# Attention by masked fp32 strip scores, without stacks in DRAM, in the order that the first token half needs

## The edit

K and Q stay in fp32 in SBUF. K is written twice, once with the even and once with the odd heads' rows set to zero (`krows`, by a mask on the row in the evacuation); a score matmul takes a strip of 32 rows, which holds two heads, of the masked K and of Q, in fp32. The splits, the stores, the read-backs and `projf` of this attention go; those of layer 1 stay. The weights are loaded by two queues, biases and mask come as contiguous rows and are transposed on TensorE, the first experts' weights are issued at the start, and eight bf16 matmuls stand ahead of TensorE's work. The plan first does what the first half needs; `project` 4 to 7 and `v_project` 2 and 3 come after its attention, the second half's groups 4 and 5 stand between the steps of the delta's normalisation, and within a group the head transposes and the normalisation come a group later than before. GpSimd's context splits wait for the first two expert units.

```diff
-TURNS = [("ctx", 0, 0), ("ctx", 0, 1), ("w", 0), ("w", 1), ("x", 0, 0), ("x", 0, 1), ("ctx", 1, 0), ("ctx", 1, 1),
-         ("w", 2), ("x", 1, 0), ("x", 1, 1), ("w", 3)]
+TURNS = [("ctx", 0, 0), ("ctx", 0, 1), ("w", 0), ("w", 1), ("x", 0, 0), ("x", 0, 1), ("w", 2), ("w", 3),
+         ("ctx", 1, 0), ("ctx", 1, 1), ("x", 1, 0), ("x", 1, 1)]
+TURN_BANK = (0, 1, 2, 3, 0, 1, 4, 5, 4, 5, 4, 5)
+PROJECT_BANK = (4, 5, 6, 7, 4, 5, 4, 5)
 W_NAMES = ("Wk", "Wq", "Wv", "Wo")
-XT_BANK = (2, 4, 4, 4)
+XT_BANK = (4, 4, 4, 4)
 ...
-    return 2 * (u % 2) if u < 16 else 4
+    return 2 * (u % 2) if u < 24 else 4
 ...
-    plan = st("ln_in", 0) + st("turn", 0, 1, 2) + st("ln_out", 0) + st("project", 0) + st("turn", 3, 4, 5)
-    plan += st("project", 1) + st("ln_in", 1) + st("turn", 6, 7, 8) + st("ln_out", 1) + st("tanh")
-    plan += st("v_project", 0, 1) + st("turn", 9, 10, 11) + st("project", 2, 3)
+    plan = st("key_masks") + st("ln_in", 0) + st("turn", 0, 1, 2) + st("bias_turn") + st("project", 0) + st("turn", 3)
+    plan += st("ln_out", 0) + st("project", 2) + st("turn", 4, 5) + st("mask_turn") + st("project", 1)
     def attention(g, first=0):
         late = [[], [], [], []]
         if g - 2 >= first:
-            late[0] = st("normalise", g - 2)
-            late[1] = st("turn2", g - 2)
-            late[2] = st("turn2_copy", g - 2)
+            late[0] = st("turn1", g - 2)
+            late[1] = st("normalise", g - 2)
+            late[3] = st("turn2", g - 2) + st("turn2_copy", g - 2)
         if g - 1 >= first:
             late[1] = late[1] + st("values", g - 1)
-            late[2] = late[2] + st("values_copy", g - 1)
-            late[3] = st("turn1", g - 1)
-        return [late[0] + st("score", 4 * g)] + [st("score", 4 * g + j) + late[j] for j in range(1, 4)]
+            late[2] = st("values_copy", g - 1)
+        return [st("score", 4 * g + j) + late[j] for j in range(4)]
     def attention_end(g):
         w = g // 2
-        return [st("normalise", g - 1) + st("turn2", g - 1) + st("values", g), st("turn2_copy", g - 1) + st("values_copy", g),
-                st("wo", w - 1) + st("turn1", g), st("normalise", g), st("turn2", g), st("turn2_copy", g), st("wo", w)]
-    plan += weave(attention(0), st("project", 4, 5)) + weave(attention(1), st("project", 6, 7) + st("v_project", 2, 3))
-    plan += flat(attention(2)) + flat(attention(3))
-    plan += flat(weave(attention_end(3), [[x] for x in st("score", 16, 17)], keep=True))
-    second = [[x] for x in st("score", 18, 19)] + attention(5, 4) + attention(6, 4)
-    plan += flat(weave([[x] for x in st("delta_in", 0) + st("delta_out", 0) + st("ln_in", 2) + st("ln_out", 2)],
-                       second[:4], keep=True))
+        return [st("turn1", g - 1) + st("values", g), st("normalise", g - 1) + st("values_copy", g),
+                st("turn2", g - 1) + st("turn2_copy", g - 1) + st("turn1", g), st("normalise", g) + st("wo", w - 1),
+                st("turn2", g) + st("turn2_copy", g), st("wo", w)]
+    first = attention(0)
+    plan += flat(first[:2]) + st("project", 3) + st("turn", 6, 7) + st("ln_in", 1) + flat(first[2:]) + st("v_project", 0)
+    plan += st("ln_out", 1) + flat(attention(1)) + st("v_project", 1) + st("tanh")
+    plan += weave(attention(2), st("turn", 8, 9)) + weave(attention(3), st("turn", 10, 11))
+    end = attention_end(3)
+    plan += end[0] + end[1] + st("project", 4) + end[2] + st("project", 5) + end[3] + end[4] + st("project", 6) + end[5]
+    second = [st("project", 7) + st("v_project", 2, 3)] + attention(4, 4) + attention(5, 4) + attention(6, 4)
+    second = [second[q] + second[q + 1] for q in (0, 2, 4, 6)] + second[8:]
+    plan += st("delta_in", 0) + second[0] + st("delta_out", 0) + second[1] + second[2] + st("ln_in", 2) + second[3] + st("ln_out", 2)
     plan += st("xt", 0) + second[4] + st("route", 0)
 ...
-        projf = silu_sb
 ...
+        krows = krep[:, :, :, :].rearrange("p a h t -> p (a h t)").bitcast(F32).rearrange("p (a c t) -> p a c t", a=2, c=KC)
+        qrows = qrep[:, :, :, :].rearrange("p a h t -> p (a h t)").bitcast(F32)[:, 0:KC * NT * P].rearrange("p (c t) -> p c t", c=KC)
 ...
+        def load_weight(eng, w):
+            eng.dma_start(wraw[:, w, :, :], rows(a["L0_xattn_" + W_NAMES[w]])).then_inc(s[f"w_loaded{w}"], 16)
 ...
+        def score_probs(u):
+            g, jj = u // 4, u % 4
+            heads = probs[:, g % 2, :, :].rearrange("p (r a) t -> p a r t", a=2)
+            return heads[:, jj % 2, 2 * (jj // 2):2 * (jj // 2) + 2, :]
 ...
-            for w in range(4):
-                sp.dma_start(wraw[:, w, :, :], rows(a["L0_xattn_" + W_NAMES[w]])).then_inc(s[f"w_loaded{w}"], 16)
-                if w == 1:
-                    load_ctx(1)
-                if w == 0:
-                    for j, bb in enumerate(("bk", "bq")):
-                        sp.dma_start(bqk[:, j, :], a["L0_xattn_" + bb].rearrange("(c p) -> p c", p=P),
-                                     allow_slow_non_contiguous=True).then_inc(s["qkb_loaded"], 16)
+            load_weight(sp, 0)
+            load_weight(sp, 2)
+            load_ctx(1)
+            sp.dma_start(bv[:, :], a["L0_xattn_bv"].partition_broadcast(P)).then_inc(s["bv_loaded"], 16)
 ...
-            def project(u):
-                pair, which, signal = u // 2, (1, 0)[u % 2], ("k_stored", "q_stored")[u % 2]
-                sp.wait_ge(s["split_done"], u + 1)
-                if pair:
-                    sp.wait_ge(s[signal], 16 * pair)
-                sp.dma_start(part_dram[which, pair].rearrange("a p t -> p a t"), parts[:, u % 4, :, :]).then_inc(s[signal], 16)
-                if u % 2 == 1 and pair < 2:
-                    stack_pair(pair)
-            def stack_pair(pair):
-                sp.wait_ge(s["k_stored"], 16 * (pair + 1))
-                stack_load(sp, krep, pair % 2, 1, pair, K_TERM, s[f"k_stacked{pair}"])
-                sp.wait_ge(s["q_stored"], 16 * (pair + 1))
-                stack_load(sp, qrep, pair % 2, 0, pair, Q_TERM, s[f"q_stacked{pair}"])
-            def score(u):
-                if u in (8, 16):
-                    sp.wait_ge(s["scores_done"], u)
-                    stack_pair(u // 8 + 1)
-                if u == 8:
-                    for k in range(WR):
-                        load_expert(k, (0, 1, 2))
-                    load_mx(0), load_mx(1)
+            def first_experts():
+                for k in range(WR):
+                    load_expert(k, (0, 1, 2))
+                load_mx(0), load_mx(1)
 ...
+            for j, bb in enumerate(("bk", "bq")):
+                gp.dma_start(bias_rows[KC * j:KC * j + KC, :], a["L0_xattn_" + bb].rearrange("(c p) -> c p", p=P)).then_inc(s["qkb_loaded"], 16)
+            gp.dma_start(mask_i, a["mask_BxS2_ik0"].rearrange("b (k p) -> (b k) p", p=P)).then_inc(s["mask_loaded"], 16)
 ...
-            gp.wait_ge(s["split_done"], 8)
+            gp.wait_ge(s["evacuated"], len(TURNS))
+            gp.wait_ge(s["a_done"], 2)
             for u in range(4):
                 n, c = u // 2, u % 2
-                src, rest = ctxT[:, c, HALF * n:HALF * n + HALF], silu_sb[:, 0, :]
-                if u == 0:
-                    gp.wait_ge(s["k_stored"], 64)
-                    gp.wait_ge(s["q_stored"], 64)
+                src, rest = ctxT[:, c, HALF * n:HALF * n + HALF], mt1
 ...
+            def warm_up():
+                pe.wait_ge(s["idb_made"], 1)
+                for _ in range(8):
+                    pe.matmul(bank[:, 6, :].rearrange("p (q t) -> p q t", q=4), identb[:, :],
+                              identb[:, :].unsqueeze(1).broadcast_to([P, 4, P]), start=True, stop=True)
+            def bias_turn(_):
+                pe.wait_ge(s["qkb_loaded"], 32)
+                claim(7, "bias_placed", 3)
+                pe.transpose(bank[:, 7, 0:2 * KC], bias_rows, identf[0:2 * KC, 0:2 * KC]).then_inc(s["small_turned"], 1)
 ...
-                pe.wait_ge(s["evacuated"], (3, 8, 6, 11)[2 * kind + n])
-                claim(4 + u % 2, "proj_high", u + 1)
+                pe.wait_ge(s["evacuated"], turned_by(("w", kind), *((("ctx", "x")[kind], n, k) for k in range(KC))))
+                bk = PROJECT_BANK[u]
+                claim(bk, *((f"query_rows{n}", c + 1) if kind else (f"key_rows{c}", 2 * n + 2)))
 ...
-                pe.wait_ge(s[f"k_stacked{g // 2}"], 128)
-                pe.wait_ge(s[f"q_stacked{g // 2}"], 128)
-                slot = (g // 2) % 2
-                for hh in range(2):
-                    claim(bk + hh, "exp_done", u + 1)
-                    j = 2 * jj + hh
-                    for kc in range(2):
-                        m = pe.matmul(bank[:, bk + hh, S * kc:S * kc + S],
-                                      krep[:, slot, j, col + P * kc:col + P * kc + P], qrep[:, slot, j, col:col + S],
-                                      start=True, stop=True)
+                pe.wait_ge(s[f"key_rows{c}"], 2 * n + 2)
+                pe.wait_ge(s[f"query_rows{n}"], c + 1)
```

(135 more changed lines are left out.)

77 lines of the change are left out of this document (33 added, 44 removed).

## The computation

```python
H, NH, HD = 256, 16, 16
def proj(x, W, b, L):
    y = x @ W.T + b
    return y.reshape(B, L, NH, HD).transpose(0, 2, 1, 3)
q = _nan_clean(proj(hs, Wq, bq, S))          # S = 256 queries of each of B = 4 batches
k = _nan_clean(proj(at, Wk, bk, T))          # T = 256 keys, from the context
v = _nan_clean(proj(at, Wv, bv, T))
scores = jnp.einsum('bhsd,bhtd->bhst', q, k) / scale
scores = jnp.clip(scores, -50.0, 50.0)
attend = (attention_mask.astype(jnp.float32) > 0.5)[:, None, None, :]
scores = jnp.where(attend, scores, -10000.0)
scores = jnp.clip(scores, -50.0, 50.0)
probs = jax.nn.softmax(scores, axis=-1)
ctx = jnp.einsum('bhst,bhtd->bhsd', probs, v)
delta = _nan_clean(ctx @ Wo.T + bo)          # then scaled, normalised, gated, added to x
...
output = _expert_ffn(x, Ws1, Wsg, Ws2)       # layer 0: a shared and 7 routed experts
...                                          # layer 1: gated cells on the context, then a block-quantised FFN
```

## The kernel as it stood

| what | value |
|---|---|
| median of 3 runs | 512.23 us (510.86 to 516.92) |
| profiled execution, its own time | 515.3 us |
| its span in the trace | 513.2 us |
| mean granted TensorE clock | 0.877 |
| TensorE matmul busy | 367.6 us (72%) |
| VectorE busy | 360.7 us (70%) |
| ScalarE busy | 191.5 us (37%) |
| GpSimd busy | 154.5 us (30%) |
| chain that ended last, by engine | PE 36%, DVE 33%, issue 14%, ACT 7%, DMA 6%, POOL 3% |

### Profiler output for the unedited kernel

The page is one execution under the profiler, slowest core; times in us unless marked ns, Lnnn a source line. Parts: engine busy times, 40 slices in busy tenths (PEclk is TensorE's granted clock), DMA queues, the critical chain, the costliest instruction groups (busy, mean ns, idle before and its releaser), DMA issues.

```text
span 513.2 us, 6734 instructions
## 1 busy us (share of the span) xinstructions
PE 367.6 (72%) x2188; PEld 248.2 (48%) x2192; DVE 360.7 (70%) x875; ACT 191.5 (37%) x336; POOL 154.5 (30%) x150
## 2 busy tenths in 40 slices
PE   4773866628998869796985878787685478751665
PEld 2442443414565658684853656565463236531333
DVE  3173786295663497978788666765998687689895
ACT  2332752232541412251334446453202658722331
POOL 5068038200002544444632541213501220030230
PEclk9997997856999988998998899998987759977686
DMA  8499999950110221330398491355100193000001
GB/s 203 126 131 161 131 205 227 294 82 0 42 36 26 63 82 42 100 104 1 111 201 184 81 187 40 67 98 84 21 0 1 52 136 40 2 1 0 20 11 51
DMA packets 47009, 44.20 MB, mean 86 GB/s; under 512 B 6304, under 2 KB 45952, under 8 KB 46976
## 3 DMA queue, kind: packets, MB, share of 16 engines
q1 hardware_dynamic: 44768, 40.53, 40.1%
q0 software_dynamic: 1152, 2.20, 1.8%
q10 hardware_dynamic: 1056, 1.05, 0.7%
HBM read 36.43 MB, written 7.34 MB: 85 GB/s over the span
## 4 chain that ended last, share of the span: by engine, by line
PE 36%; DVE 33%; issue 14%; ACT 7%; DMA 6%; POOL 3%; SPq 2%; DVEq 0%; ACTq 0%; POOLq 0%
PE bank L849 10%; PE bank L875 5%; PE bank L777 4%; DVE probs L1274 3%; DMA probs<-in_L_xattn_Wq 3%; PE bank L949 2%; PE bank L985 2%; DVE mxraw L1562 2%; DVE tok L1233 2%; DVE mam L1404 2%; PE bank L734 2%; DVE probs L1489 2%; DMA krep<-part_dram 1%; PE bank L897 1%; PE bank L761 1%
## 5 line engine op out<-in xcount | busy, mean ns | idle before, releaser
L875 PE MATMUL bank<-wexp,wT 128*128 128x256 f32 x192 | 55.4, 415 | 9.4 <-DVE x L1396 9.3
L1274 DVE TENSOR_SCALAR probs<-probs,hi 128x512 f32<-128x512 f32 x64 | 33.7, 580 | 31.5 <-ACT probs L1046 31.5
L849 PE MATMUL bank<-tok_r,probs_r 128*128 128x512 f32 x104 | 46.8, 450 | 9.6 <-DVE wT L1385 6.8
L1098 ACT ACTIVATE silu_sb<-bank 128x512 f32<-128x512 f32 x32 | 19.1, 597 | 85.6 <-PE bank L849 85.6
L660 POOL TENSOR_TENSOR wexp_r<-wexp,probs_r 128x1024 fp32r<-128x1024 f32 x13 | 31.3, 2405 | 57.3 <-ACT probs_r L1057 57.2
L1046 ACT ACTIVATE probs<-bank 128x1024 f32<-128x1024 f32 x32 | 32.3, 1027 | 41.9 <-PE bank L761 41.9
L585 POOL TENSOR_TENSOR mx_grid<-parts,bl 128x1024 bf16<-128x1024 fp8e4 x9 | 17.2, 1908 | 95.2 <-DVE parts L1565 95.2
L875 PEld LDWEIGHTS bank<-wexp,wT 128*128 128x128 f32 x192 | 37.6, 206 | 16.7 <-issue 11.8
L849 PE MATMUL bank<-tok_r,wexp_r 128*128 128x512 f32 x104 | 41.8, 402 | 0.0
L1489 DVE SCALAR_TENSOR_TENSOR probs<-bank,dexp 128x384 f32<-128x384 f32 x48 | 26.5, 556 | 21.7 <-PE bank L935 15.9
L570 POOL TENSOR_TENSOR mxraw<-mxraw,mx_grid 128x512 f32<-128x512 f32 x12 | 15.3, 1275 | 62.2 <-DVE mx_grid L1430 62.2
(11 more groups left out here) (256 smaller groups left out, 923.3 us busy)
## 6 DMA issues: line engine op xcount, KB each, us to landing
krep<-part_dram SPq DMA_DIRECT2D x64, 128.0 KB, 6.3
qrep<-part_dram SPq DMA_DIRECT2D x64, 128.0 KB, 7.3
wexp<-in_L_ffn_W SPq DMA_DIRECT2D x28, 256.0 KB, 4.4
part_dram<-parts SPq DMA_DIRECT2D x12, 384.0 KB, 3.2
wexp<-in_L_ffn_Wg SPq DMA_DIRECT2D x14, 256.0 KB, 4.6
part_dram<-parts POOLq DMA_DIRECT2D x4, 384.0 KB, 7.4
x<-in_x ACTq DMA_DIRECT2D x2, 512.0 KB, 9.2
ctx<-in_ctx SPq DMA_DIRECT2D x2, 512.0 KB, 9.4
```

Source lines behind the costliest of these rows:

```text
L849: mm = pe.matmul(bank[:, bk, :], lhs, rhs, start=(kk == 0 and q == 0), stop=(kk == KC - 1 and q == len(terms) - 1))
L875: mm = pe.matmul(bank[:, 2 + pair, D * t:D * t + D], hid[k % 2][m][:, col:col + P], wexp[:, k % WR, 2, m, :], start=(m == 0), stop=(m == 1))
L1098: act.activation(silu_sb[:, w % 2, :], bank[:, 0, :], ACT.Silu if direct else ACT.Tanh, scale=1.0 if direct else 0.5).then_inc(s["sigmoid_ ...
L1274: ins = v.tensor_scalar(w, w, hi[:, 2 * b + kc:2 * b + kc + 1], EM50, ALU.min, ALU.max)
```

## Measured

The kernel now needs 3.6% less time.

The changed kernel took 496.47 us (median of 4 runs, 495.67 to 497.24) against 514.58 us for the kernel before (510.86 to 517.65) in the same comparison: a ratio of 0.9637, with a 95% interval of 0.9586 to 0.9689. It is faster by 18.1 us; the profiled executions have spans of 513.2 and 494.6 us, 18.6 us apart.

A forecast was written before the change was run, and what follows sets the result against it. Where the change acts, a chain of dependent steps, not an engine, was taken to bound the kernel. The terms, 26 + 5 - 5 - 5 - 3, gave 18 to 22 us gained, taken as 22: 490 us, range 474 to 504.

The forecast's parts named there:

- First scores at about 20 us: Start of the kernel: without the trip through DRAM the first scores start at about 20 us, not 46.6, taking 26 us off.
- Shorter groups in the first half: First half's attention: the later order of transposes and normalisation shortens its groups by about 5 us.
- fp32 scores in the full stretch: Where TensorE is busy 25.2 of 27 us: 8 to 11 dearer score units cost 4 to 14 us, taken as 5.
- Delta and normalisation 5 us longer for more scores to clamp: Delta's normalisation, VectorE busy 12.9 of 14 us: more scores to clamp make it about 5 us longer.
- the second half's projections 3 us: Second half: its projections are no longer hidden under waits and cost some 3 us net.
- The context splits on GpSimd cost little: GpSimd's context splits move beside busier VectorE work and cost little, since they still end before their data is wanted.
- A warmer TensorE at the start: Start of the kernel: a warmer TensorE was the reason to take 22 us from a summed gain of 18 to 22.
- The way to the other side: Strips one after another at half clock: second half's 16 units cost 48 us against 31 gained, 529 us; slower, chance 0.05.

## Afterwards

### Why the prediction was right, and which terms were mis-sized

The forecast was 490 us, 474 to 504, and faster with a chance of 0.87; the kernel took 496.5. The main cause is what the forecast named: the first scores had to wait for a trip of K and Q through DRAM, and no longer do. With a smaller trip put back alone (the first experts' weights are loaded later with it, at no cost that shows), the changed kernel took 511.4 us, 15.0 us more, which is most of the 18.1 us gained. With the kernel before given only the new loads, it took 506.5 us, 9 us less by its ratio, so the loads are the second part. That the sum came out close is in part luck. Single terms were off by 2 to 5 us, to either side, and these errors nearly cancel: the gains were 35.9 us where 35 were forecast (the warmer TensorE counted in), and the losses 17.3 where 13 were.

- *First scores at about 20 us, 26 us won.* They came at 17.7 us, 28.9 us won. With the old stacks and only the new loads they come at 38.7 us: 7.9 us are the loads' and 21.0 us come with the trip, its splits and issues gone. The forecast read the end of the read-back as 38.6 us and left the 8 us up to the first scores unexplained. 38.6 us is K's part alone: Q's eight transfers are issued up to 34.7 us, land 8.2 to 11.9 us later, and the first scores follow at 46.6. So the trip itself was 19.7 us.
- *Shorter groups in the first half, 5 us.* 7.0 us, from 56.4 to 49.4 us. With the old order inside the groups put back this stretch took 55.2 us, so 5.8 us hang on the order. The mechanism was right.
- *fp32 scores in the full stretch, 5 us.* This term was mis-sized by about half. A score unit (two heads, four matmuls) did take 1.06 us (forecast: 0.9, or 1.7 with strips one after another), but I counted 8 to 11 units, and all 16 of the second half now stand behind the first half's attention, where 13 did before. With bf16 scores, 0.33 us a unit, that half got 10.4 us shorter and the kernel took 486.9 us, 9.5 us less. Against the 0.44 us of the old stacks that makes about 9 us, an estimate (10.4 times 0.62 over 0.73).
- *Delta and normalisation 5 us longer for more scores to clamp, the second half's projections 3 us.* The stretch of the delta's normalisation grew by 5.8 us, but not for the clamps: 5.4 us of it are the last projection and two V projections (1.96 and 3.45 us in the chain from 67.2 us on), which before were done in the first half's attention. So the projections were 5.4 us and not 3, and about 0.4 us is left for the clamps where 5 were forecast, though VectorE was busy 18.4 us there and 14.7 before.
- *The context splits on GpSimd cost little.* This held. Beside them VectorE's clamps took 706 ns each between 90.5 and 137.4 us, and 482 ns before, 4 us in all; but TensorE was busy all of that stretch, so VectorE was not what it waited for.
- *A warmer TensorE at the start, up to 4 us more.* The warm-up matmuls brought nothing: without them the kernel took 497.3 us, not to be told from 496.5, and the first projection took 1.98 us in both. The clock at the start did change, from 3.79 us for the projection of Q to 1.91, but this is already in the 28.9 us of the first scores, and the forecast counted it beside them.

What the second half gave back, 15.4 us, is not accounted for to the end. The dearer scores (about 9 us) and the moved projections (5.4 us) come near to it, but the moved projections were not put back alone, and the lower clock described below is in neither.

The way to the other side (strips one after another at half the clock, 529 us) did not come (16 units at 3.06 us more are 49 us, not the 48 of that sum): a unit took 1.06 us, and 1.07 with its four matmuls in the other order. But half the clock did touch the stretch. Windows of the changed kernel:

```profile
80.00:88.00 8.00, 5.65 (x40) 2.56 (x40) 6.22 (x26) 1.34 (x2) 0.00 (x0) 0.50 0.00 0
...
90.50:101.50 11.00, 10.99 (x37) 7.76 (x38) 3.75 (x14) 2.45 (x4) 0.00 (x0) 0.50 0.00 1
```

The routing's 16 records take 3.5 us where they took 1.96 before, and the first expert matmuls, eight records, 6.6 us. TensorE had stood still 2.0 us for VectorE's clamps ahead of 81.5 us and 3.3 us for the normalisation ahead of 90.5 us. With bf16 scores it was much the same (3.6 and 5.4 us), so most of it is no part of their price. In the kernel before the clock was also 0.50 from 103.0 to 120.6 us, but there it was up again (0.91) when the routing ran. What this costs against the kernel before was not measured by itself.

### What to carry to other kernels

Price a trip through DRAM by the wait of the first consumer and add the clock: here 10.9 us of waiting cost 14.5, since TensorE came back at half speed. Cheaper arithmetic reached by data movement (0.44 us a unit from stacks) can lose to dearer arithmetic without it (1.06 us). Whether the dearer one is paid does not show in TensorE's busy share alone: in the first half TensorE was busy 91% of the time, and still bf16 scores saved nothing there, as TensorE then waited for VectorE's clamps and ScalarE's exponentials and ran at a lower clock; in the second half, 10.4 of 11.7 us were paid. So count units by the stretch in which they will stand after the change, not in which they stood before, and look in each stretch for the engine that limits next.

### What the runs showed of the hardware

Taking TensorE work out of a stretch that was 91% full did not shorten it: with bf16 scores TensorE had 6.9 us less to do between 17.9 and 67.2 us and waited 6.8 us longer, its granted clock fell from 1.00 to 0.90, and other matmuls became slower (32 value records 3.64 and 3.25 us in place of 1.90 and 1.86).

A wait ahead of TensorE cost more than its length. With a trip put back, 10.9 us without a matmul were followed by 7.5 us at a granted clock of 0.50, in which the same scores and projection took 7.5 us instead of 3.9.

Two bf16 matmuls of 32 rows on different strips run side by side: four take 0.33 us, against 0.44 on all rows, and the two of a pair start 3 ns apart, against 109 ns between neighbours on all rows. The Trainium skill, "TensorE: Matmul & The Clock Gate", Part 3, "The mechanism", says that matmuls on different row strips overlap, and the traces agree. It also says that matmuls start in the order in which they are written. With that rule, putting both fp32 matmuls of one strip first should have lengthened the unit, unless the two records of one fp32 matmul overlap, and it stayed at 1.07 us; which of the two it is, no run here shows.
